# Attention block on eight cores: units of 32 rows with 16 heads in place of 128 rows with 4

**Profile.** One profiled execution on the slowest core, in us unless ns is written; L12 is line 12 of the kernel. 1 busy time (PEld: TensorE's weight loads), 2 busy tenths in 40 slices (PEclk: granted clock), 3 DMA queues, 4 the chain that ended last, 5 costly groups with the idle time before them and its releaser, 6 DMA issues.

```text
span 308.1 us, 6362 instructions; the slowest of 8 cores (304.9 to 308.1 us)
## 1 busy us (share of the span) xinstructions
PE 283.7 (92%) x1753; PEld 258.0 (84%) x1753; DVE 231.0 (75%) x525; ACT 171.7 (56%) x325; POOL 87.0 (28%) x87
## 2 busy tenths in 40 slices
PE   7757999999899999999999999999999999899922
PEld 7656998999788989998889999998889999788921
DVE  3368799757999667548997776479995799999454
ACT  2456968454777661345896623356976534595300
POOL 1609999824000007661000084000000036400000
PEclk9897999999999999999999999999999999999995
DMA  6771222224000001334000013100000102000000
GB/s 132 188 212 36 74 68 70 66 69 102 4 0 0 4 1 38 100 74 99 1 2 0 4 34 75 65 2 1 0 2 1 36 2 69 4 1 0 19 1 17
DMA packets 14353, 12.91 MB, mean 42 GB/s; under 512 B 4711, under 2 KB 11751, under 8 KB 14318
## 3 DMA queue, kind: packets, MB, share of 16 engines
q1 hardware_dynamic: 10336, 12.21, 15.1%
q10 hardware_dynamic: 3982, 0.29, 1.0%
HBM read 12.22 MB, written 0.28 MB: 41 GB/s over the span
## 4 chain that ended last, share of the span: by engine, by line
PE 73%; DVE 10%; issue 8%; DMA 4%; ACT 3%; DVEq 1%; POOL 0%; ACTq 0%; SPq 0%; POOLq 0%
PE product L531 30%; PE score L531 26%; PE shared L531 12%; DVE y L1071 2%; DMA logits<-w_q 2%; DVE largest L1020 2%; DMA turned<-sum_row 2%; PE product L555 1%; ACT logits L745 1%; PE shared L613 1%; DVE score L1010 1%; PE max_rows L624 1%; DVE logits L1034 1%; PE max_rows L717 1%; DVE p_lo L1039 1%
## 5 line engine op out<-in xcount | busy, mean ns | idle before, releaser
L818 ACT ACTIVATE logits<-score 128x512 f32<-128x512 f32 (+1 forms) x72 | 41.2, 574 | 49.3 <-DVE largest L1020 41.1
L531 PE MATMUL score<-u_hi,ht_hi 128*128 128x512 f32 (+3 forms) x192 | 65.9, 343 | 1.3 <-ACT logits L818 1.1
L531 PE MATMUL product<-p_hi,h_hi 128*128 128x512 f32 (+3 forms) x192 | 65.6, 342 | 1.0 <-DVE c_lo L910 0.7
L531 PE MATMUL score<-u_lo,ht_hi 128*128 128x512 f32 (+3 forms) x192 | 65.1, 339 | 0.0
L531 PE MATMUL score<-u_hi,ht_lo 128*128 128x512 f32 (+3 forms) x192 | 65.1, 340 | 0.0
L531 PE MATMUL product<-p_lo,h_hi 128*128 128x512 f32 (+3 forms) x192 | 65.1, 339 | 0.0
L531 PE MATMUL product<-p_hi,h_lo 128*128 128x512 f32 (+3 forms) x192 | 65.0, 340 | 0.0
L1020 DVE TENSOR_TENSOR largest<-score,largest 128x512 f32<-128x512 f32 (+7 forms) x88 | 45.8, 520 | 11.5 <-DVE score L1010 6.2
L1039 DVE TENSOR_TENSOR p_lo<-logits,p_hi 128x512 fp32r<-128x512 f32 (+1 forms) x72 | 46.7, 666 | 7.4 <-ACT p_hi L829 7.3
L822 ACT ACTIVATE logits<-logits 128x512 f32<-128x512 f32 (+1 forms) x72 | 41.5, 600 | 16.5 <-DVE logits L1034 16.2
L500 POOL TENSOR_TENSOR raw<-raw,base 128x512 f32<-128x512 f32 (+1 forms) x8 | 10.8, 1348 | 141.1 <-PE shared L531 141.1
(11 more groups left out here) (139 smaller groups left out, 467.1 us busy)
## 6 DMA issues: line engine op xcount, KB each, us to landing
logits<-x SPq DMA_DIRECT2D x4, 512.0 KB, 6.2
raw<-w_v SPq DMA_DIRECT2D x8, 256.0 KB, 5.1
raw<-w_o SPq DMA_DIRECT2D x8, 256.0 KB, 2.8
raw<-w_q SPq DMA_DIRECT2D x6, 256.0 KB, 3.3
raw<-w_k_t SPq DMA_DIRECT2D x6, 256.0 KB, 2.8
base<-w_v_last SPq DMA_DIRECT2D x4, 256.0 KB, 5.2
logits<-w_q SPq DMA_DIRECT2D x2, 256.0 KB, 6.7
logits<-w_k_t SPq DMA_DIRECT2D x2, 256.0 KB, 5.3
```

What stands on the lines that cost most here:

```text
L531: mm = pe.matmul(dst, lhs[a], rhs[b], start=start and i == 0, stop=stop and i == 2)
L818: act.activation(logit_cols(v, f), score_bank(v, f)[:, 0:fill_width(v, f)], ACT.Copy).then_inc(copied, 1)
```

**Old kernel.**

| what | value |
|---|---|
| time, median of 3 | 311.75 us (311.24 to 312.62) |
| profiled execution: its span | 308.1 us, slowest of 8 cores (304.9 to 308.1) |
| TensorE matmuls busy | 283.7 us, 92%, 1753 matmuls |
| VectorE busy | 231.0 us, 75% |
| ScalarE busy | 171.7 us, 56% |
| GpSimd busy | 87.0 us, 28% |
| VectorE: running maximum of a score fill, L1020 | 520 ns, x88 |
| VectorE: logits less the maximum, L1034 | 523 ns, x96 |
| VectorE: low part of the exponentials, L1039 | 666 ns, x72 |
| VectorE: scale and add a head's output, L1071 | 482 ns, x32, 15.4 us |
| DMA | 12.91 MB, 42 GB/s over the span |
| chain that ended last | TensorE 73%, VectorE 10%, issue 8%, DMA 4%, ScalarE 3% |

**Reference program.**

```python
def block(x):                                   # x: 1 x 2048 x 256
    h = layernorm(x)
    q, k, v = h @ w_q + b_q, h @ w_k + b_k, h @ w_v + b_v      # 256 -> 16 x 128
    logits = einsum('bthd,bThd->bhtT', q, k) / sqrt(128)       # causal mask
    x = x + einsum('bhtT,bThd->bthd', softmax(logits), v) @ w_o + b_o
    return x + quant_dequant(layernorm(x)) @ quant_dequant(w_ffn).T
```

**Change tried.** A unit becomes 32 own rows with all 16 heads, again 512 columns. It needs key tiles 0 to 2u + 1, the last of them for 16 of its 32 rows, and units are taken in the order 3, 4, 2, 5, 1, 6, 7, 0. All `q` and `u` steps stand ahead of the first scores; all `a` and `p` steps stand behind the last products. The inverse sums are spread over the partitions and multiplied onto a pair of heads before the output projection, which then accumulates over all 16 heads in one PSUM tile for each row tile. The host lays the weights out so that a tile is one contiguous transfer. The logits of all units share a ring of 17 fills.

```diff
-QUAD = 4
-QUADS = HEADS // QUAD
-UNITS = QUADS * HALVES
-COLS = QUAD * P
+ROWS = 2 * STEP
+UNITS = OWN // ROWS
+COLS = HEADS * ROWS
+PAIRS = HEADS // 2
...
-        out.append([(first_tile + k, k * STEP, P - k * STEP, k * STEP, P),
-                    (first_tile + n - k, P - k * STEP, k * STEP, 0, P)])
...
+ORDER = (3, 4, 2, 5, 1, 6, 7, 0)
+FILLS = [[(j, 0) for j in range(2 * unit + 1)] + [(2 * unit + 1, STEP)] for unit in ORDER]
...
+HI_ON = "AAAAAADAAADAAADA"
+LO_ON = "PPPPPPPPDPPPPDPP"
...
-WARM_MORE = [16, 10, 8, 8]
+WARM_MORE = [24, 8, 8, 40]
...
+PE_ORDER = ("ioiiqquuquuquuquuquqxuuquxuuuSSSxxSSSSSStxSmSSxSSSSxSVSxVtSVmSSVSVSVSVtVSSSSVVSVmSVSSVSSSSVVVVtSVSm"
+            "SVSVVSVtVVSSSSVSVVSVSVSmSVVSVSSSVVVtVSSSmVSVVVSSSSSVVVSSVVVVVVVVVVVSSSSSSStmtVwVVVVVVVVVVmVVVVVVrVba"
+            "aarabaaapapppppppppppppppizfzf")
...
+            def scores(v, f):
...
+                dst = fill_cols(score_bank(v, f), v, f)
+                for c in range(DC):
+                    mm = three(dst, (ht_hi[:, c, keys], ht_lo[:, c, keys]),
+                               [unit_cols(u[:, c, unit, :], v, f) for u in (uc_hi, uc_lo)], c == 0, c == DC - 1)
...
+            def attended(k):
...
+                    for e in range(2):
+                        at, cols = slice(e * P, (e + 1) * P), slice((2 * k + e) * ROWS, (2 * k + e + 1) * ROWS)
+                        dst = bank[:, e * OWN:(e + 1) * OWN].rearrange("p (u q) -> p u q", u=UNITS)
+                        mm = three(dst, (w[:, 0, c, at], w[:, 1, c, at]), (uc_hi[:, c, :, cols], uc_lo[:, c, :, cols]),
+                                   i == 0 and e == 0, i == DC - 1 and e == 1)
...
+            def projected(r, k):
...
+                for e in range(2):
+                    mm = three(shared[:, r, 0:DM], (head[:, 0, e, at], head[:, 1, e, at]), (w[:, 0, e, :], w[:, 1, e, :]),
+                               k == 0 and e == 0, k == PAIRS - 1 and e == 1)
...
+            def attended(k):
...
+                dve.tensor_tensor(dst, src, by, ALU.mult).then_inc(head_scaled, 1)
...
+            def add_attended(r):
...
+                dve.tensor_tensor(y[:, r, :], shared[:, r, 0:DM], y[:, r, :], ALU.add).then_inc(attended_done, 1)
```

More of the change, by code:

```diff
@@ L38 @@
 SCORE_BANKS = 3
-WARM_UP = 31
-WARM_MORE = [16, 10, 8, 8]
+SLOTS = 17
 PARTS = 5
 RAWS = 2
+STAGED = 7
+TILE_SLOTS = 4
+HEAD_SLOTS = 4
 SUM_ROW = DM - 1
[L48 to L51, removed]
-        out.append([(first_tile + k, k * STEP, P - k * STEP, k * STEP, P),
-                    (first_tile + n - k, P - k * STEP, k * STEP, 0, P)])
-    out.append([(first_tile + n // 2, P // 2, P // 2, 0, P // 2)])
-    return out
@@ L58 @@
-DIAGONAL = P // STEP
-FILLS = [diagonal_fills(0), [[(j, 0, P, 0, P)] for j in range(DIAGONAL)] + diagonal_fills(DIAGONAL)]
+SCRATCH = 8192
+WARM_UP = 31
+WARM_MORE = [24, 8, 8, 40]
+ORDER = (3, 4, 2, 5, 1, 6, 7, 0)
+FILLS = [[(j, 0) for j in range(2 * unit + 1)] + [(2 * unit + 1, STEP)] for unit in ORDER]
 N_FILLS = [len(f) for f in FILLS]
-N_SEGS = [sum(len(s) for s in f) for f in FILLS]
-N_MASKED = len(diagonal_fills(0))
 def fill_no(v, f):
-    return v // 2 * sum(N_FILLS) + v % 2 * N_FILLS[0] + f
@@ L70, in seg_no @@
-def seg_no(v, f):
-    return v // 2 * sum(N_SEGS) + v % 2 * N_SEGS[0] + sum(len(s) for s in FILLS[v % 2][:f])
+    return sum(N_FILLS[:v]) + f
 def is_diagonal(v, f):
-    return f >= N_FILLS[v % 2] - N_MASKED
+    return f >= N_FILLS[v] - 2
 def last_fill(v):
[L80 to L85, removed]
+    return N_FILLS[v] - 1
@@ L86, with fill_width @@
+def fill_width(v, f):
+    return HEADS * (ROWS - FILLS[v][f][1])
+ALL_FILLS = [(v, f) for v in range(UNITS) for f in range(N_FILLS[v])]
+FIRST_USE = {g: next((v, f) for v, f in ALL_FILLS if FILLS[v][f][0] // GROUP == g) for g in range(GROUPS)}
+GROUP_FIRST_USED = {vf: g for g, vf in FIRST_USE.items()}
+ALL_UNITS = [(v,) for v in range(UNITS)]
+MOVED = UNITS - 2
+TURNED = [(v,) for v in range(MOVED, UNITS)]
+ALL_PAIRS = [(k,) for k in range(PAIRS)]
 ALL_GROUPS = [(g, c) for g in range(GROUPS) for c in range(DC)]
-ALL_UNITS = [(v,) for v in range(UNITS)]
@@ new lines @@
+FRONT += [("u", PAIRS - 1, c) for c in range(DC)]
+FRONT_NO = {s: n for n, s in enumerate(FRONT)}
+FRONT_BANKS = 5
+HEAD_BANKS = 5
+TILES = [("q", 0)] + [s for k in range(1, PAIRS) for s in (("q", k), ("k", k - 1))] + [("k", PAIRS - 1)]
+TILE_NO = {t: n for n, t in enumerate(TILES)}
+LATE = [("v", k) for k in range(PAIRS)] + [("o", k) for k in range(PAIRS)]
+LATE_NO = {t: n for n, t in enumerate(LATE)}
+HI_ON = "AAAAAADAAADAAADA"
+LO_ON = "PPPPPPPPDPPPPDPP"
+HI_ON_ACT = [(n,) for n in range(len(TILES)) if HI_ON[n] == "A"]
@@ L94 @@
+HI_ON_DVE = [(n,) for n in range(len(TILES)) if HI_ON[n] == "D"]
+LO_ON_DVE = [(n,) for n in range(len(TILES)) if LO_ON[n] == "D"]
+LO_ON_POOL = [(n,) for n in range(len(TILES)) if LO_ON[n] == "P"]
+PROJECTED = [(0, k) for k in range(6)] + [(1, 0), (0, 6), (1, 1), (1, 2), (0, 7)] + [(1, k) for k in range(3, PAIRS)]
+PROJECTED_NO = {s: n for n, s in enumerate(PROJECTED)}
 FP8_STEPS = 8
@@ L96 @@
 ROOT_STEPS = 5
[L97 to L117, removed]
+PE_KINDS = {"i": [(k,) for k in range(len(WARM_MORE))], "o": [()], "q": ALL_PAIRS, "u": KEYED, "x": ALL_GROUPS, "S": ALL_FILLS, "t": ALL_UNITS,
+            "m": ALL_UNITS, "V": ALL_FILLS, "r": TURNED, "b": TURNED, "a": ALL_PAIRS, "p": PROJECTED, "w": [()], "z": ROW_TILES, "f": ROW_TILES}
@@ L126 @@
[L126 to L133, removed]
@@ L148, with attention_ffn @@
 POOL_STEPS = in_order(POOL_KINDS, POOL_ORDER)
[L152 to L159, removed]
+def attention_ffn(nc, x, x_own, columns, row_no, w_q, w_k, w_v, w_v_last, w_o, b_o, w_ffn, turned, inverse_rows, out):
     with ExitStack() as ctx:
@@ L181, in attention_ffn @@
[L181 to L197, removed]
+        h_parts = sb("h_parts", [P, 2, KT, DM], F32R)
+        h_hi, h_lo = (h_parts[:, i, :, :] for i in range(2))
+        ht_parts = sb("ht_parts", [P, 2, DC, SEQ], F32R)
+        ht_hi, ht_lo = (ht_parts[:, i, :, :] for i in range(2))
@@ L229, in norm_space @@
             return (n, 6), (n, 2), (n,), (n,), (n,)
[L233 to L239, removed]
-        last_norms = laid(logits[0][:, 4 * HALVES * DM:], *norm_space(HALVES))
@@ new lines, in attention_ffn, with query_head @@
+        staged = slots(0, STAGED)
+        own_rows = logits[:, STAGED, :].rearrange("p (n d) -> p n d", n=HALVES)
+        bo_rows = logits[:, STAGED + 1, 0:DM]
+        x_slot = STAGED + 2
+        x_rows = slots(x_slot, KT * DM // COLS).rearrange("p s (n d) -> p (s n) d", d=DM)
+        own_t = parts[:, 0, :, :].rearrange("p s (c n) -> p s c n", c=DC)
+        own_t_hi, own_t_lo = (own_t[:, i, :, :] for i in range(2))
+        def query_head(k):
+            return parts[:, 1 + k % HEAD_SLOTS, :, :].rearrange("p s (e n) -> p s e n", e=2)
@@ new lines, in tile_parts @@
+        def tile_parts(t):
+            kind, k = t
+            at = TILE_NO[t] % TILE_SLOTS if t in TILE_NO else None
+            if at is not None:
+                return tiles[:, at, :, :]
+            if kind == "v" and k < TILE_SLOTS:
+                return tiles[:, k, :, :]
+            if kind == "o" and k >= PAIRS // 2:
+                return parts[:, k - PAIRS // 2, :, :]
+            at = k - TILE_SLOTS if kind == "v" else k + PAIRS - TILE_SLOTS
+            return ht_parts[:, :, :, :].rearrange("p s c n -> p (s c n)")[:, at * 2 * COLS:(at + 1) * 2 * COLS].rearrange("p (s n) -> p s n", s=2)
@@ new lines, in attention_ffn @@
+        inv_slot = (fill_no(UNITS - 1, last_fill(UNITS - 1)) + 1) % SLOTS
+        inv = slots(inv_slot, UNITS)
+        temp_slot = inv_slot + UNITS
+        yq_rows, yq_magic = (logits[:, i, :].rearrange("p (n d) -> p n d", n=HALVES) for i in range(2))
+        inverse_room = 1 + max(n for n in range(len(ALL_FILLS)) if inv_slot <= n % SLOTS < temp_slot)
+        assert N_FILLS[-1] == DC and inv_slot > 2 and temp_slot + 2 <= SLOTS and sorted(ORDER[:MOVED]) == list(range(1, 1 + MOVED))
+        wf_t = parts[:, PARTS - 1, :, :].rearrange("p s (b n) -> p s b n", b=DC)
@@ L245, in attention_ffn, with head_part @@
+        wf_t_hi, wf_t_lo = (wf_t[:, i, :, :] for i in range(2))
+        yq_t = uc_hi[:, 0, 0, :].rearrange("p (b n) -> p b n", b=DC)
+        def head_part(k):
+            return h_parts[:, :, :, :].rearrange("p s n d -> p (s n d)")[:, k * 2 * COLS:(k + 1) * 2 * COLS].rearrange("p (s e n) -> p s e n", s=2, e=2)
         score = ps("score", [P, SCORE_BANKS, COLS])
@@ L312, in need, with tile_used, no_of, tile_there @@
                 eng.wait_ge(s, value)
-        def shared_bank(*step):
-            return shared[:, SHARED_NO[step] % SHARED_BANKS, :]
-        def filled(eng, *step):
-            eng.wait_ge(bank_filled, SHARED_NO[step] + 1)
+        def tile_used(t):
+            kind, k = t
+            return FRONT_NO["q", k] + 1 if kind == "q" else FRONT_NO["u", k, DC - 1] + 1
+        def no_of(n, on, engine):
+            return on[:n + 1].count(engine)
```

(193 more changed lines are left out.)

703 lines of the change are left out of this document (338 added, 365 removed).

**Estimate beforehand.** The prediction took TensorE to bound the kernel between the opening and the last 15 us. Its terms, 312 - 18 - 3 + 1 - 12 + 4, summed to 284 us; it predicted 283 us, range 272 to 298 us.

**Outcome.** Faster: a run takes 3.1% less time than it did.

The changed kernel took 302.3 us (300.99 to 304.28, four executions), against 312.07 us before, now the median of four: ratio 0.969, 95% interval 0.966 to 0.973. The profiled execution has a span of 299.5 us, 8.6 us less than the 308.1 us of before. TensorE issued 1491 matmuls in place of 1753.

What follows compares the result with a forecast made beforehand.

Steps and rivals of the forecast that it cites:

- the narrow matmuls gone: Diagonal fills of scores and products: whole 512-column matmuls replace narrow pieces, 1.1 us gained for each of 8 sets, 18 us.
- Twelve microseconds from the opening: Before the first scores: all query work comes first, scores start near 34 us with 17 us more work done, gaining 12 us.
- The tail stays: End of the kernel: the tail, with TensorE busy 4.9 of 10 us, was to stay as it was.
- 4 us of waits: Denser demand on VectorE, 2 us for each 2.7 us fill, and the short units give back 4 us.
- The removed additions of VectorE: VectorE's 32 additions, 15 us, go away but were taken as mostly off the path, with no term in the sum.
- the shorter last value projection: Last value projection: no longer cut into 128-column matmuls, 24 fewer at 120 ns, saving 3 us.
- new transposes: Sixteen more transposes were to give back 1 us.

**Why the prediction was wrong: the opening gave nothing.**

The change was forecast to take 312 us to 283 us, range 272 to 298. The direction was right, the size was three times too large: it went to 302.3 us, 9.8 us less, outside the range. The gain comes from the narrow matmuls taken away, about 14 us; the step that failed is the 12 us that the opening was to give, and it gave nothing.

**The main cause of the gain, the narrow matmuls gone: right, a little too large.** The prediction said that diagonal pieces of 64 to 192 columns cost about as much as 256 columns, and that whole 512-column matmuls in their place save 18 us. With 22 of the 24 cuts of that kind put back in scores and in products alike (448 + 64, 384 + 128 and 320 + 192 columns in place of 512), the kernel took 315.5 us, 13.2 us more than 302.3. For all 24 that is about 14 us, an estimate. This alone is more than the whole 9.8 us of the outcome.

**Twelve microseconds from the opening: wrong, and this step failed.** The prediction put all query work first, priced it by the weights' transfer (21 us) and by GpSimd's low parts (18 us), and had scores start at 34 us. They start at 47.0 us. Before the change they started at 29.6 us with 48 query matmuls done; now 192 are done, 17.3 us more work for 17.4 us more time, a gain of nothing. The engine left out of the price was VectorE. It makes the low part of every query and of every query multiplied by its key weights, 7.0 us for the 16 operations of 256 columns and 10.7 us for the 16 of 512 columns in the opening, and also normalises the rows and makes three high parts of weights; it was busy 19.4 of the 20 us from 20 to 40 us. The chain of waits from 10 to 47 us has 13.4 us of VectorE in it and no transfer and no step of GpSimd. With 6.3 us of further work given to VectorE in the opening, scores started 4.5 us later and the kernel took 306.1 us, 3.8 us more.

**Inside that step, a cost that no line of the plan shows.** The change moved a few columns of scratch of the normalisation from PSUM to SBUF. Operations on four columns that had taken 0.17 us then took 1.26, 1.12 and 0.84 us, each until about the end of GpSimd's running operation, and TensorE waited 3.8 us behind them and ran at a mean granted clock of 0.57 from 34 to 38 us. With the scratch back in PSUM and nothing else changed but a wait that keeps that storage safe, scores started at 43.0 us and the kernel took 297.6 us, 4.7 us less. The start is 4.1 us earlier, a third of the 13 us between the forecast 34 us and 47.0 us; how the rest divides among VectorE's other steps was not measured. The Trainium skill, "SBUF — State Buffer", section "SBUF: two separate sides", says that a GpSimd operation and a VectorE operation that runs in a mode of two ports, or has two SBUF inputs while the GpSimd operation reads SBUF, exclude each other for the whole instruction; the trace agrees, with 1.26 us against 0.17 us for the same four columns.

**The tail stays, and 4 us of waits: too small.** The prediction left the end as it was and gave 4 us back in waits. TensorE is idle for 4.4 us between 225.3 and 230.4 us, in two waits of 1.1 and 3.3 us, and runs at half clock until about 235 us. The unit of 16 fills nearly fills the ring in which logits are kept, 17 fills, and by the order of steps older products are used up by then; that this is the reason is argued, not shown. Beside this gap lies a second chain: the late value and output weights, one behind the other, and behind them in the queue the transfer of the inverse sums, which lands at about 268.3 us and for which the value projections wait. With the products reordered to cover the gap, its two waits became 1.9 and 2.7 us, and the kernel got slower, 310.7 us, since the late weights and the transfer of the inverse sums started later and TensorE waited 13.0 us for them. With the same order and those transfers moved ahead, it took 299.1 us, 3.2 us less than the changed kernel; how much of that is the order and how much the transfers was not separated. The transfer of the inverse sums moved alone gave 302.8 us, no gain, and in the profiled execution six of eight cores had a mean granted clock of 0.81 from about 242 us on where the other two kept 1.00.

**The removed additions of VectorE: held in this sense.** VectorE no longer adds 32 head outputs; the prediction left their 15 us out of the sum as mostly off the path. Putting the narrow matmuls back undid the whole gain although the additions stayed away.

The sum in place of 284: 312.1 less 14 for the pieces, less about 2 for the shorter last value projection net of new transposes, nothing for the opening, and about 6 us back in waits and low clock, where 4 were forecast, is 302. The first term rests on the measured 13.2 us, the second on the count of matmuls, the third on the start of the scores; the last is what is left and was not measured as a whole. The new order and the moved transfers together recovered 3.2 us.

**What to carry to other kernels.**

Moving work ahead of the main loop is a gain only if each engine on its way has room: add up every engine's work in that stretch, the evictions too, not the transfers and matmuls alone. A scratch of four columns can cost microseconds when GpSimd works beside VectorE, and PSUM was the better place for it here. Before work is reordered, look at which transfers hang on it: the new order alone cost 8.4 us here, because the last transfers started later with it, and with those moved ahead the same order was 3.2 us faster than the changed kernel.

**What the runs showed of the hardware.**

A small VectorE operation with its operands in SBUF lasted until about the end of GpSimd's operation beside it (0.17 us became 0.84 to 1.26 us), while `RECIPROCAL` of the same four columns stayed at 0.17 and 0.18 us between them. A larger one, `TENSOR_SCALAR` of 512 columns from SBUF to SBUF, took 1.34 and 1.53 us beside GpSimd and 0.42 us without it, and that stayed so when the scratch went back to PSUM.

With the inverse sums' transfer moved, the granted clock of most cores settled at 0.81, between the two levels of 1.2 and 2.4 GHz, after TensorE had come back from its idle time, had run at 0.50 and had reached 1.00 for 4 us. It stayed there to the end of the projections although TensorE was never idle for long; the first 24 matmuls of the value projections then took 3.29 us where they took 2.96. Cores 0 and 1 of the same execution did not show it. In the four executions of that kernel six to eight cores had a mean clock of 0.93 to 0.95, against 0.96 to 0.99 on the cores of the changed kernel. What decides it was not found.
